# The routing of the last groups laid between the first expert tiles, and one of four penalties made by ScalarE

## The chip, the core and the metric

The kernel runs on one core of one Trainium2 chip. The metric is the device time of one execution in microseconds. The kernel before takes 767.23 us, the median of three runs from 766.66 to 767.75.

## What is computed

The input x has 128 graphs of 128 nodes of 128 features; adj gives each pair of nodes one of five edge types (0 is no edge).

```python
def gnn(hidden, adj, a0, a1, a2, a3):
    e0, e1, e2, e3 = (leaky_relu(einsum('bid,bjd->bij', hidden * a, hidden), 0.2) for a in (a0, a1, a2, a3))
    alpha = where(adj == 1, e0, -9e15)
    ...                                    # adj == 2, 3, 4 choose e1, e2, e3
    return matmul(softmax(alpha, -1), hidden)

def ffn(x, gate_w, gate_b, w1, w2, w3):    # 16 experts, hidden width 256
    probs = softmax(x @ gate_w + gate_b)
    top_probs, top_idx = top_k(probs, 2)   # the two weights are then divided by their sum
    expert_out = (silu(x @ w1[e]) * (x @ w2[e])) @ w3[e]
    return sum over the two chosen experts of weight * expert_out

x = x + gnn(layernorm(x), adj, ...)
x = x + ffn(layernorm(x), ...)
```

## The kernel before

**First stage, attention.** The 128 graphs go in 32 groups of four (G = 32). A loop of steps s = -1 to 37 is unrolled by `steps`, and in each step every engine does its own part for several groups at once, by lags: `on(2)` means that in step s the work is for group s - 2. TensorE turns the normalised rows of group s (L995), makes the scores of group s - 1 for all four edge types in one go (L1012) and adds the penalties with an identity matmul (L1016), turns the weights of group s - 2 (L1024) and the new rows of group s - 4 (L1032), makes the weighted sums (L1040), every other step the places of a pair of groups in the experts' lists (L1055 to L1061), and the gates (L1071). ScalarE copies adj to bf16 (L615), scales the turned rows by a0 to a3 (L628), makes the exponentials (L636), the normalised rows (L645) and two copies out of PSUM (L653, L658). VectorE makes four penalties from the bf16 adj, one instruction an edge type (L850, 0 or NEG_INF / SLOPE), takes the maximum over the four types (L776), the new rows (L842), their statistics (L748), the scaled logits, the two best experts (L866, L870), the one-hots and their sums, and from the places the slot of each row (L822 to L834). GpSimd makes the norms with a pow (L552), the second gate weight (L562), and sends each group's rows to their places in `first_list` in HBM by four indirect DMAs (L569, `to_send`).

With `LAST_LAG = 6` the steps 32 to 37 only drain: the last score is in step 32, the last rows are sent in step 37. In step 34 VectorE makes an early list from the counts of the first 26 groups (`early_list`, EARLY = 26), with which the first 36 tiles are known before all groups are routed.

**Second stage, experts, in two passes** (first and second choice). Each pass has 72 tiles of 256 rows. 12 slots (S) hold a tile's rows (`xin`) and a copy of its expert's two first matrices (`we`, in the memory of the attention stage, `late`). SP loads a slot when the tile before in it has been written (`s_z`): the rows (L435) and a copy of the weights (L425). Per tile, TensorE makes gate and up (L1124), turns the next tile (L1138) and makes the output of the tile before (L1148); ScalarE makes silu (L667) and copies the turned tile out of PSUM (L671); VectorE multiplies (L964), in pass 1 normalises the tile two ahead (L969), and adds the weighted output to the rows (L977); GpSimd writes a tile's rows by two indirect DMAs to `second_list` (L581, pass 1) or to the output (L593, pass 2). `tiles` writes the first and last tiles out one by one and loops over the rest; `between(j)` puts other work behind tile j. Here it holds the lists of all tiles (`lists`, VectorE, behind tiles -2 to 6), the table's way through HBM (L684, L687) and one pad of the lists a tile (L676, from tile 4), both on ScalarE's queue.

Four PSUM banks (psT, psE, psO, psL) hold the small results of the attention stage; in the expert stage banks 0 and 1 take the turned tiles (psX) and banks 2 and 3 the outputs (psY), in turns. TensorE's output matmuls wait until the rows of three tiles back have been added:

```python
                    done(pe, s_y, n, u, -3)
                    done(pe, s_hid, n, u, -1)
```

What SP waits for ahead of the first tile is the sends of the first 26 groups and the early list:

```python
            for i in range(SB):
                sp.wait_ge(s_scat[i], len(range(i, EARLY, SB)) * T * 16)
            sp.wait_ge(s_w, 3 * E * 16)
            sp.wait_ge(s_etable, 1)
            for u in range(S):
                load_whole(0, early_word(0, u), u)
```

Of the kernel before, what the change touches and what calls it, by code (L numbers as in the profile page):

```python
# [3 lines left out]


def gnn_then_moe(nc: bass.Bass, x, adj, a0, a1, a2, a3, gate_w, gate_b, w1, w2, w3, out):
# [22 lines left out]
    NEG_INF = -9e15  # L29
# [23 lines left out]
    LAST = 5  # L53

# [23 lines left out]
    with ctx:  # L78
# [6 lines left out]
        def sem(name):  # L85
# [8 lines left out]
        late = sb("late", [P, max((3 * K + 6) * C, S * 2 * UP)])  # L94
        hTa = late[:, (2 * K + 6) * C:(3 * K + 6) * C].rearrange("p (k c) -> p k c", k=K), \
            late[:, 0:K * C].rearrange("p (k c) -> p k c", k=K)
        score = late[:, K * C:(K + 1) * C]
        prob = late[:, (K + 1) * C:(K + 3) * C].rearrange("p (q c) -> p q c", q=2)
        adjt = late[:, (K + 3) * C:(K + 5) * C].bitcast(i32).rearrange("p (q c) -> p q c", q=2)
        adjb = late[:, (K + 5) * C:(K + 6) * C].bitcast(bf16)[:, 0:C]  # L100
        pen = late[:, (K + 6) * C:(2 * K + 6) * C].bitcast(bf16).rearrange("p (q k c) -> p q k c", q=2, k=K)
        identb = sb("identb", [P, P], bf16)
# [3 lines left out]
        norm = sb("norm", [P, 2, 2, T, 2])  # L106
        minus_half = sb("minus_half", [P, 2, T])
# [104 lines left out]
        psX = [bank[0], bank[1]]  # L212
        psY = [bank[2], bank[3]]
# [21 lines left out]
        s_pen = sem("s_pen")  # L235
        s_sel = sem("s_sel")
# [25 lines left out]
        s_e2 = sem("s_e2")  # L262
        s_den = sem("s_den")
# [32 lines left out]
        CONSTS = 10  # L296
# [21 lines left out]
        LAST_LAG = 6  # L318
# [4 lines left out]

        def to_send(s):

            if s < G + 2:
                return range(max(s - 7, 0), max(s - 6, 0))
            return {G + 2: range(0), G + 3: range(G - 5, G - 3), G + 4: range(G - 3, G - 2)}.get(s, range(G - 2, G))
# [39 lines left out]
        def _(sp):  # L368
# [5 lines left out]
            def load_adj(g):  # L374
                wait(sp, s_adjb, g - 1)
                sp.dma_start(adjt[:, g % 2, :].rearrange("p (t d) -> p t d", t=T),
                             adj_v[:, ds(g * T, T), :]).then_inc(s_adj[g % 2], 16)
# [88 lines left out]
            for u in range(S):  # L466
                load_whole(0, early_word(0, u), u)
# [31 lines left out]
        def _(pool):  # L499
# [3 lines left out]
            nc.gpsimd.memset(before[:, :], 0.0).then_inc(s_const, 1)  # L503
            nc.gpsimd.memset(zeroE[:, :], 0.0).then_inc(s_const, 1)
# [24 lines left out]

            def step(s, on):  # L530
                if on(5):
                    g = s - 5
                    wait(pool, s_scat[g % SB], g // SB * (T * 16))
                    pool.wait_ge(s_sh, s + 1)
                    nc.gpsimd.tensor_copy(stage_v(g % SB)[:, :, DEST].bitcast(i32), dest[:, ds(g * T, T)]
                                          ).then_inc(s_dest, 1)
                    nc.gpsimd.tensor_copy(stage_v(g % SB)[:, :, RSTD:SHIFT + 1], norm[:, (s + 1) % 2, 1, :, :]
                                          ).then_inc(s_dest, 1)
                if s < G + 4:
                    ln, b = norms(s), s % 2  # L540
                    wait(pool, s_st1, min(s + 2, G))
                    wait(pool, s_st2, s - 3)
                    nc.gpsimd.tensor_scalar(veps[:, b, ln, :], stats[:, b, ln, :, 2], 1.0 / D, EPS, ALU.mult, ALU.add
                                            ).then_inc(s_ve, 1)
                    wait(pool, s_sh, s + 1)
# [60 lines left out]
        def _(act):  # L606
# [52 lines left out]

            steps(step)  # L660

            def tile(n, u, on):
                w = u % 2
                if on(0):
                    done(act, s_hid, n, u, -2)
# [533 lines left out]
```

## Time and profile before

| | us |
|---|---|
| runs: median, lowest, highest | 767.23, 766.66, 767.75 |
| the profiled execution | 766.9 |
| its span, first to last instruction | 764.7 |
| TensorE matmuls busy | 689.0 (90%) |
| VectorE busy | 517.9 (68%) |
| GpSimd busy | 531.6 (70%) |
| ScalarE busy | 385.3 (50%) |
| mean granted TensorE clock, share of full | 0.976 |

The span begins with the first instruction on the core and ends with the last; 2.2 us of the execution lie around it. A busy time is the time in which the engine had an instruction in work; it says nothing of whether the others waited for it. The attention steps fill the span up to some 306 us, the drain goes to 331 us, pass 1 of the experts to 540 us and pass 2 to the end.

### The profile page before, as it was taken

To read this page: it belongs to the slowest core of one execution; us is meant where nothing else is said; L and a number is where in the kernel's file an instruction comes from. 1 tells how busy PE (TensorE), PEld (TensorE's weight loads), DVE (VectorE), ACT (ScalarE), POOL (GpSimd) and SP (SyncE) were. 2 spreads that over 40 slices of the span, in tenths; PEclk is the share of its full clock that TensorE was granted. 3 is DMA by queue.
4 is the path that set the end of the run, shared out by engine and by line. 5 is a ranking of instruction groups with operands and counts; after the bars stand their busy time and mean duration, and the time that the engine had idled before them with its cause. 6 is when DMAs were issued, how large, how long until landed. Compare 5 with 4: busy or idle time off the path is not lost.

```text
span 764.7 us, 17656 instructions
## 1 busy us (share of the span) xinstructions
PE 689.0 (90%) x4422; PEld 563.3 (74%) x4423; DVE 517.9 (68%) x1770; ACT 385.3 (50%) x947; POOL 531.6 (70%) x668
## 2 busy tenths in 40 slices
PE   4788888888888889679999999999999999999991
PEld 2455555555555556569999999999898999999991
DVE  3889999999999999766655655655444444444441
ACT  5888888888888885223333333333233333333330
POOL 4245888778878877677777776766666666666663
PEclk9999999999999999679999999999999999999996
DMA  6233444443322211087999987675798776778820
GB/s 178 64 96 112 126 125 128 129 132 91 95 88 88 84 44 38 19 250 190 294 295 297 298 259 240 223 244 173 230 310 265 228 246 218 236 239 256 251 92 0
DMA packets 127460, 133.26 MB, mean 174 GB/s; under 512 B 16362, under 2 KB 98545, under 8 KB 127378
## 3 DMA queue, kind: packets, MB, share of 16 engines
q1 hardware_dynamic: 107008, 94.66, 41.1%
q0 software_dynamic: 15616, 34.38, 13.4%
q10 hardware_dynamic: 4754, 3.25, 1.5%
q8 instruction: 36, 0.59, 0.3%
q14 instruction: 46, 0.38, 0.2%
HBM read 52.28 MB, written 41.19 MB: 122 GB/s over the span
## 4 chain that ended last, share of the span: by engine, by line
PE 55%; ACT 21%; issue 12%; POOL 8%; DVE 1%; DMA 0%; POOLq 0%; ACTq 0%; DVEq 0%
PE psS L1124 25%; PE bank L1148 13%; ACT late L628 9%; POOL out_dram L593 8%; ACT late L636 6%; PE bank L1040 5%; ACT h L645 4%; PE bank L1071 4%; PE bank L1138 3%; ACT probT L653 2%; PE bank L995 2%; PE psS L1012 1%; PE bank L1059 1%; DMA X<-in_x_dram 0%; ACT hT L626 0%
## 5 line engine op out<-in xcount | busy, mean ns | idle before, releaser
L1124 PE MATMUL psS<-xT,late 128*128 128x256 f32 (+1 forms) x1280 | 246.5, 340 | 2.1 <-ACT xT L671 1.5
L964 DVE TENSOR_TENSOR hid<-silu,psS 128x512 f32<-128x512 f32 x144 | 99.1, 688 | 169.7 <-PE psS L1124 161.1
L1124 PEld LDWEIGHTS psS<-xT,late 128*128 128x128 f32 x1280 | 199.3, 192 | 18.8 <-issue 1.8
L593 POOL DMA_INDIRECT out_dram<-xin x144 | 141.6, 983 | 67.2 <-issue 60.6
L667 ACT ACTIVATE silu<-psS 128x512 f32<-128x512 f32 x144 | 86.0, 597 | 200.6 <-PE psS L1124 199.2
L581 POOL DMA_INDIRECT second_list<-xin x144 | 143.4, 996 | 52.4 <-issue 47.5
L569 POOL DMA_INDIRECT first_list<-stage,slot x128 | 133.2, 1041 | 50.0 <-issue 37.1
L1148 PE MATMUL bank<-wts,hid 128*128 (+1 forms) x1152 | 152.4, 275 | 0.7 <-issue 0.7
L1148 PEld LDWEIGHTS bank<-wts,hid 128*128 128x128 f32 x1152 | 140.0, 192 | 1.0 <-issue 1.0
L1012 PE MATMUL psS<-late,hT 128*128 128x512 f32 x256 | 117.6, 602 | 2.9 <-ACT late L628 2.8
L977 DVE SCALAR_TENSOR_TENSOR xin<-bank,xin 128x128 f32<-128x128 f32 x288 | 87.2, 344 | 28.9 <-PE bank L1148 28.2
L671 ACT ACTIVATE xT<-bank 128x256 f32<-128x256 f32 x144 | 55.5, 385 | 76.7 <-PE bank L1138 75.2
L1012 PEld LDWEIGHTS psS<-late,hT 128*128 128x128 f32 x256 | 46.8, 193 | 49.2 <-issue 46.3
L776 DVE TENSOR_REDUCE late<-psS 128x512 f32<-128x2048 f32 x32 | 73.0, 2281 | 7.8 <-PE psS L1016 7.7
L628 ACT ACTIVATE late<-bank,acol 128x512 f32<-128x512 f32 x128 | 77.3, 694 | 0.0
L1040 PE MATMUL bank<-h,probT 128*128 128x128 f32 x256 | 38.0, 293 | 28.4 <-ACT probT L653 28.4
L552 POOL TENSOR_TENSOR norm<-veps,minus_half 128x8 f32<-128x8 f32 (+1 forms) x37 | 62.0, 1674 | 0.0
L1040 PEld LDWEIGHTS bank<-h,probT 128*128 128x128 f32 x256 | 31.8, 195 | 36.0 <-ACT probT L653 36.0
L1138 PE MATMUL bank<-ident,xin 128*128 128x128 f32 x288 | 55.3, 274 | 1.0 <-DVE xin L969 1.0
L645 ACT ACTIVATE h<-X,norm 128x128 f32<-128x128 f32 x128 | 52.9, 498 | 2.5 <-POOL norm L556 2.5
L636 ACT ACTIVATE late<-late,negmax 128x128 f32<-128x128 f32 x128 | 50.0, 416 | 5.5 <-DVE negmax L807 5.5
L1138 PEld LDWEIGHTS bank<-ident,xin 128*128 128x128 f32 x288 | 39.3, 142 | 10.7 <-DVE xin L969 1.1
(154 smaller groups left out, 806.9 us busy)
## 6 DMA issues: line engine op xcount, KB each, us to landing
late<-wts SPq DMA_DIRECT2D x160, 256.0 KB, 3.0
xin<-second_list SPq DMA_DIRECT2D x48, 262.0 KB
X<-in_x_dram SPq DMA_DIRECT2D x32, 256.0 KB, 2.9
late<-in_adj_dram SPq DMA_DIRECT2D x32, 256.0 KB, 3.5
xin<-first_list SPq DMA_DIRECT2D x48, 134.0 KB
xin<-second_list SPq DMA_DIRECT2D x48, 131.0 KB
wts<-in_L_ffn_w_dram SPq DMA_DIRECT2D x48, 128.0 KB
xin<-first_list SPq DMA_DIRECT2D x48, 67.0 KB
```

The costliest lines, as they stand in the source:

```text
L569: pool.indirect_dma_start(first_list[:, :], bass.IndirectOffsetOnAxis(ap=slot[:, g % SB, t:t + 1], axis=0), stage_v(g % SB)[:, t, :], None ...
L581: pool.indirect_dma_start(second_list[:, :], bass.IndirectOffsetOnAxis(ap=xin[:, u, k, SLOT1:SLOT1 + 1].bitcast(i32), axis=0), xin[:, u, k ...
L593: pool.indirect_dma_start(out_rows[:, :], bass.IndirectOffsetOnAxis(ap=xin[:, u, k, DEST:DEST + 1].bitcast(i32), axis=0), xin[:, u, k, 0:D ...
L628: last = nc.scalar.activation(hTa[s % 2][:, k, :], psT[:, :], ACT.Copy, scale=acol[:, k:k + 1])
L636: last = nc.scalar.activation(prob[:, p, c], prob[:, p, c], ACT.Exp, bias=negmax[:, p, t:t + 1], accum_out=rowsum[:, p, t:t + 1])
L964: v.tensor_tensor(hid[:, w, :], silu[:, w, :], psU[w], ALU.mult).then_inc(s_hid[u % TURNS], 1)
L977: last = v.scalar_tensor_tensor(at, psY[1 - w][:, t * D:(t + 1) * D], xin[:, k, t, GATE[r]:GATE[r] + 1], at, ALU.mult, ALU.add)
L1012: mm(psS[:, t, :], hT[:, g % 2, t * D:(t + 1) * D], hTa[g % 2][:, :, t * D:(t + 1) * D], start=True, stop=False)
L1040: last = mm(psO[:, c], probT[:, c], h[:, g % HB, c], start=True, stop=True)
L1124: last = mm(out[:, c * W2 + rows.start:c * W2 + rows.stop], at[:, half * H + c * P:half * H + (c + 1) * P], xT[:, w, rows], start=True, st ...
L1138: last = nc.tensor.transpose(psX[1 - w][:, t * P:(t + 1) * P], xin[:, k, t, ROW:ROW2], ident[:, :])
L1148: last = mm(psY[1 - w][:, t * D:(t + 1) * D], hid[:, 1 - w, at:at + P], wts[:, ds(e[t] * EW + (UP + c * D), D)], start=(c == 0), stop=(c = ...
```

## The change

The steps end with step 32 (`LAST_LAG = 1`). What was left of the last groups is written out by hand: some of it behind the steps, the rest in `last_groups(j)`, behind tile j of pass 1, on TensorE, VectorE and GpSimd, and in `table_and_pads(j)` on ScalarE. The parts of the step became functions of the group or pair (`turn_weights`, `places_taken`, `gates`, `scale`, `top`, `choices`, `route`, `new_rows`, `second_stats`, `norms_of`, `places_and_norms`, `second_gate`, `send`); their instructions are the ones of before. For the last two pairs the ratio of the two gates is a pow on GpSimd (base e) in place of an exponential on ScalarE. The early list is made in step 32, and its count has a place in psL. The attention stage's memory moves behind the weight slots 0 to 2 (FREE = 3), so that these can be filled earlier; slot 3 waits for the last weights to be turned. psX and psY become halves of one bank each (psT and psO), and TensorE's output matmuls wait for the rows of two tiles back. ScalarE normalises the tiles of pass 1 in VectorE's place. The lists of all tiles come behind tiles 12 to 20, the pads from tile 17 on, two a tile, the table behind tiles 21 and 24. In the attention steps the penalty of edge type 1 is a Square on ScalarE: (2^28 x adj - 2^28)^2, subtracted with a negative identity; the other three are 0 or 2^56. SP loads adj when the Square, not the copy, of two groups back is done.

```diff
-    NEG_INF = -9e15
+    ROOT = 2.0 ** 28
+    SQUARES = 1
+    FREE = 3
+    LISTS = 12
+    PADS = LISTS + 5
...
-        psX = [bank[0], bank[1]]
-        psY = [bank[2], bank[3]]
+        psX = [psT[:, 0:W2], psT[:, W2:2 * W2]]
+        psY = [psO[:, 0:W2], psO[:, W2:2 * W2]]
...
-        CONSTS = 10
+        CONSTS = 12
-        LAST_LAG = 6
+        LAST_LAG = 1
...
             for u in range(S):
+                if u == FREE:
+                    sp.wait_ge(s_probTp, G)
                 load_whole(0, early_word(0, u), u)
...
+            def ratio(j):
+                pool.wait_ge(s_gap, j + 1)
+                wait(pool, s_g2, j - 1)
+                nc.gpsimd.tensor_tensor(e2[:, j % 2, :], euler[:, :], gap[:, j % 2, :], ALU.pow).then_inc(s_e2p, 1)
             steps(step)
+            places_and_norms(G - 4)
+            norms_of(G + 1)
+            places_and_norms(G - 3)
+            norms_of(G + 2)
+            places_and_norms(G - 2)
+            second_gate(G // 2 - 3)
+            send(G - 6)
+            norms_of(G + 3)
+            places_and_norms(G - 1)
+            send(G - 5)
+            def last_groups(j):                     # GpSimd
+                if j == 1:
+                    ratio(G // 2 - 2)
+                if j == 5:
+                    ratio(G // 2 - 1)
+                    second_gate(G // 2 - 2)
+                    send(G - 4)
+                if j == 6:
+                    send(G - 3)
+                if j == 8:
+                    second_gate(G // 2 - 1)
+                    send(G - 2)
+                if j == 9:
+                    send(G - 1)
-            tiles(pool, first_out, 0, 0)
+            tiles(pool, first_out, 0, 0, 1, last_groups)
...
                     nc.scalar.activation(adjb, adjt[:, s % 2, :], ACT.Copy).then_inc(s_adjb, 1)
+                    wait(act, s_S, s - 1)
+                    for k in range(SQUARES):
+                        last = nc.scalar.activation(pen[:, s % 2, k, :], adjt[:, s % 2, :], ACT.Square,
+                                                    scale=ROOT, bias=shift[:, k:k + 1])
+                    last.then_inc(s_squares, 1)
...
+                if on(2) and r == 0:                # ScalarE, tile
+                    k = (u + 2) % S
+                    wait_in(act, n, u, 2)
+                    for t in range(2):
+                        last = nc.scalar.activation(xin[:, k, t, ROW:ROW2], xin[:, k, t, 0:D], ACT.Identity,
+                                                    scale=xin[:, k, t, RSTD:RSTD + 1], bias=xin[:, k, t, SHIFT:SHIFT + 1])
+                    last.then_inc(s_xn[k % TURNS], 1)
...
             def table_and_pads(j):
+                if j == -2:
+                    weights(G - 1)
+                    ratio(G // 2 - 3)
+                if j == -1:
+                    turned_weights(G - 1)
+                if j == 0:
+                    turned_rows(G - 2)
+                if j == 3:
+                    turned_rows(G - 1)
...
-                    for k in range(K):
-                        last = v.tensor_scalar(pen[:, s % 2, k, :], adjb, float(k + 1), NEG_INF / SLOPE,
+                for k in range(SQUARES, K):
+                    last = v.tensor_scalar(pen[:, g % 2, k, :], adjb, float(k + 1), ROOT * ROOT,
                                                ALU.not_equal, ALU.mult)
...
+            def last_groups(j):                     # VectorE
+                if j == -1:
+                    second_stats(G - 2)
+                    scale(G - 4)
+                    logits(G - 4)
+                    route(G // 2 - 3)
+                if j == 0:
+                    inverse_sums(G - 1)
+                    new_rows(G - 1)
+                    top(G - 4)
+                if j == 1:
+                    second_stats(G - 1)
+                    scale(G - 3)
+                    logits(G - 3)
+                if j == 2:
+                    top(G - 3)
+                    choices(G // 2 - 2)
+                if j == 3:
+                    scale(G - 2)
+                    logits(G - 2)
+                if j == 4:
+                    top(G - 2)
+                if j == 5:
+                    route(G // 2 - 2)
+                if j == 6:
+                    scale(G - 1)
+                    logits(G - 1)
+                if j == 7:
+                    top(G - 1)
+                    choices(G // 2 - 1)
+                if j == 9:
+                    route(G // 2 - 1)
+                if j >= LISTS:
+                    lists(j - LISTS - 2)
...
+            def last_groups(j):                     # TensorE
+                if j == -1:
+                    turn_weights(G - 1)
+                if j == 0:
+                    weighted_sums(G - 1)
+                    turn_new_rows(G - 2)
+                    pe.wait_ge(s_scaled, G - 3)
+                    places_taken(G // 2 - 3)
+                    gates(G - 3)
+                    pe.wait_ge(s_x1, G)
+                if j == 1:
+                    turn_new_rows(G - 1)
+                if j == 3:
+                    places_taken(G // 2 - 2)
+                    gates(G - 2)
+                if j == 6:
+                    gates(G - 1)
+                if j == 8:
+                    places_taken(G // 2 - 1)
...
-                    done(pe, s_y, n, u, -3)
+                    done(pe, s_y, n, u, -2)
```

## Rows read from the trace of the kernel before

**Rows 1.** Time in stretches 310 to 320 us: engines' busy us, granted clock, DMA share, GB/s
```profile
310.00:320.00 10.00, 6.74 (x38) 5.93 (x36) 6.48 (x46) 1.89 (x4) 7.11 (x16) 0.54 0.09 29
```

**Rows 2.** Timeline, TensorE, from the last full step to the first expert tile
```profile
296.19 1.16 PE L1040 MATMUL bank<-h,probT 128*128 128x128 f32 x8 [0.25 <-ACT probT L653]
...
309.50 0.63 PE L1024 MATMUL bank<-ident,late 128*128 128x128 f32 x4 [3.13 <-DVE stage L842]
...
331.72 3.46 PE L1124 MATMUL psS<-xT,late 128*128 128x256 f32 x8 [0.47 <-ACT xT L671]
```

**Rows 3.** Chain of waits: start us, us; matmuls of tiles 1, 11, turn of 21
```profile
335.87 1.99 PE psS L1124 x8
...
364.62 1.73 PE psS L1124 x8
...
392.12 0.22 PE bank L1138 x2
```

**Rows 4.** Timeline, ScalarE and VectorE, one attention step: start us, us, engine, line, operation
```profile
241.13 0.65 ACT L615 ACTIVATE late<-late 128x512 bf16<-128x512 int32 x1
...
243.30 0.60 ACT L626 ACTIVATE hT<-bank 128x512 f32<-128x512 f32 x1 [1.53 <-PE bank L995]
...
244.78 0.88 DVE L850 TENSOR_SCALAR late<-late 128x512 bf16<-128x512 bf16 x4
```

**Rows 5.** DMA issues: KB each, median us to landing (last two in 285 to 350)
```profile
X<-in_x_dram SPq DMA_DIRECT2D x32, 256.0 KB, 2.9
...
late<-wts SPq DMA_DIRECT2D x12, 256.0 KB, 3.5
...
first_list<-stage,slot POOLq DMA_INDIRECT x35, 2.4
```

**Rows 6.** Timeline, GpSimd and VectorE's end of the early list, first row load of SP
```profile
304.90 0.96 POOL L569 DMA_INDIRECT first_list<-stage,slot  x1 [0.30 <-issue]
...
323.87 0.26 DVE L896 CAST etable_i<-bank 1x128 int32<-1x128 f32 x1
...
325.00 0.39 SPq L435 DMA_DIRECT2D xin<-first_list  x1
```

**Rows 7.** Timeline, one routing: ScalarE's scaling, places, VectorE's hits and new rows, the send
```profile
284.97 1.65 ACT L645 ACTIVATE h<-X,norm 128x128 f32<-128x128 f32 x4
...
288.37 0.55 PE L1059 MATMUL bank<-onehot,ones 128*128 128x224 bf16 x7
...
307.35 0.42 DVE L822 TENSOR_TENSOR hit<-bank,onehot 128x256 f32<-128x256 f32 x1
...
308.24 1.12 DVE L842 SCALAR_TENSOR_TENSOR stage<-bank,rinv,X 128x128 f32<-128x128 f32 x4
...
309.15 1.11 POOL L569 DMA_INDIRECT first_list<-stage,slot  x1 [0.82 <-POOL stage L562]
...
309.39 0.75 DVE L748 BATCH_NORM_STATS2 stats<-stage 128x6 f32<-128x256 f32 x2
```

**Rows 8.** Groups of instructions by form: line, operation, count, busy us, mean ns, idle before
```profile
L552 POOL TENSOR_TENSOR norm<-veps,minus_half 128x4 f32<-128x4 f32 x10 | 10.6, 1055 | 0.0
...
L552 POOL TENSOR_TENSOR norm<-veps,minus_half 128x8 f32<-128x8 f32 x27 | 51.4, 1904 | 0.0
...
L964 DVE TENSOR_TENSOR hid<-silu,psS 128x512 f32<-128x512 f32 x144 | 99.1, 688 | 169.7 <-PE psS L1124 161.1
...
L667 ACT ACTIVATE silu<-psS 128x512 f32<-128x512 f32 x144 | 86.0, 597 | 200.6 <-PE psS L1124 199.2
```

**Rows 9.** Timeline, GpSimd's and SP's queue: a send, a list written, slots reloaded
```profile
323.41 1.11 POOL L569 DMA_INDIRECT first_list<-stage,slot  x1 [0.53 <-issue]
...
374.86 0.99 POOL L581 DMA_INDIRECT second_list<-xin  x1 [0.30 <-issue]
...
366.34 0.38 SPq L435 DMA_DIRECT2D xin<-first_list  x1
...
379.63 0.38 SPq L435 DMA_DIRECT2D xin<-first_list  x1
```

More of the change, by code:

```diff
@@ L630, in step @@
                 if on(2):
[L631 to L639 removed]
+                    weights(s - 2)
                 if on(-1):
@@ new lines, in new_rows @@
+            def new_rows(g):
+                dve.wait_ge(s_O, g + 1)
+                dve.wait_ge(s_rinv, g + 1)
+                wait(dve, s_scat[g % SB], g // SB * (T * 16))
+                for t in range(T):
+                    last = v.scalar_tensor_tensor(stage_v(g % SB)[:, t, 0:D], psO[:, t * D:(t + 1) * D],
+                                                  rinv[:, g % 2, t:t + 1], X[:, g % XQ, t * D:(t + 1) * D],
+                                                  ALU.mult, ALU.add)
+                last.then_inc(s_x1, 1)
@@ L782, in step @@
[L782 removed]
+                    inverse_sums(s - 3)
                 if on(-1):
[L784 to L789 removed]
@@ L872, in step @@
[L872 to L885 removed]
+                    logits(s - 5)
@@ L1075, in _ @@
-            steps(step)
-            pe.wait_ge(s_before, G // 2)
-            pe.wait_ge(s_hit, G // 2)
-            mm(psL[:, 0:TOP * E], ones[:, :], before[:, :], start=True, stop=True).then_inc(s_count, 1)
+                if on(2):
+                    turn_weights(s - 2)
+                if on(4):
+                    turn_new_rows(s - 4)
+                if on(2):
+                    weighted_sums(s - 2)
+                if pair(s, 5) is not None and s < G:
+                    places_taken(pair(s, 5))
@@ new lines, in weighted_sums, with places_taken @@
+            def weighted_sums(g):
+                pe.wait_ge(s_probT, g + 1)
+                for t in range(T):
+                    c = slice(t * D, (t + 1) * D)
+                    last = mm(psO[:, c], probT[:, c], h[:, g % HB, c], start=True, stop=True)
+                last.then_inc(s_O, 1)
+            def places_taken(j):
+                pe.wait_ge(s_oh, j + 1)
+                wait(pe, s_before, j)
+                wait(pe, s_hit, j)
+                LE = TOP * E
+                at = psL[:, AT:AT + T2 * LE].rearrange("p (t e) -> p t e", e=LE)
+                oh = onehot[:, j % 2, :, :]
+                mm(at, unit[:, :], base[:, :].unsqueeze(1).to_broadcast([P, T2, LE]), start=True, stop=False)
+                mm(at, lower[:, :], oh, start=False, stop=False)
+                for t in range(T2 - 1):
+                    n = T2 - 1 - t
+                    mm(at[:, t + 1:, :], ones[:, :], oh[:, t:t + 1, :].to_broadcast([P, n, LE]),
+                       start=False, stop=False)
+                mm(at, ones[:, :], before[:, :].unsqueeze(1).to_broadcast([P, T2, LE]), start=False, stop=True
+                   ).then_inc(s_cum, 1)
@@ new lines, in gates @@
+            def gates(g):
+                pe.wait_ge(s_x1T, g + 1)
+                pe.wait_ge(s_gwc, 1)
+                wait(pe, s_scaled, g)
+                wait(pe, s_hit, max(g - 1, 0) // 2)
+                if g + 5 == EARLY + 6:
+                    pe.wait_ge(s_before, EARLY // 2)
+                    at = AT + T2 * TOP * E
+                    mm(psL[:, at:at + E], ones[:, :], before[:, 0:E], start=True, stop=True).then_inc(s_ecount, 1)
+                for t in range(T):
+                    c = (g % 2 * T + t) * E
+                    last = mm(psL[:, c:c + E], x1T[:, t * D:(t + 1) * D], gwc[:, :], start=True, stop=True)
+                last.then_inc(s_L, 1)
```

520 lines of the change are left out of this document (257 added, 263 removed).

## The prediction

> **What bounds the kernel now.** I read the span in 40 slices first. From slice 17 on TensorE is at 9 tenths nearly everywhere and no other engine is, so the expert tiles go at TensorE's pace. Slices 15 and 16 are the hole: in 310 to 320 us TensorE works two thirds of the time at a granted clock of 0.54 [rows 1], which is 1.2 GHz for nearly all of it. The timeline shows why. After the last full attention step the remaining groups drain one after the other; TensorE had stood idle 3.13 us [rows 2] before the clock fell, and the first expert matmuls took 3.46 us [rows 2] where tile 11's take 1.73 [rows 3]. From tile 1 to tile 11 the chain of waits needs 364.62 - 335.87 = 28.75 us [rows 3], 2.84 a tile with the slow first. So the change goes after the hole, and there are two things to ask of it: how early can the tiles start, and can GpSimd, which sends the last groups and also writes each tile's rows, follow an earlier start.
>
> In the attention steps the chain goes back and forth between TensorE and ScalarE. ScalarE still waits 1.53 us for TensorE before it reads the turned rows [rows 4].
>
> **The change part by part: the penalty.** VectorE saves one of four instructions, 0.88 / 4 = 0.22 us a step [rows 4], and isn't on the chain: nothing. ScalarE gains a Square. The trace has none; the nearest row is its int32 to bf16 copy of the same size, 0.65 us [rows 4], and two of these are the upper bound (a Square has a bias pointer, the copy none). It stands right after that copy, so it lies in the 1.53 us wait: no cost, and if that cover were gone 0.65 x 32 = 21 us. The Trainium skill (ScalarE: Activation LUTs, Rules for kernel authors) says multiplications belong on VectorE, which is up to three times faster in bf16. The trace agrees on the sizes (0.22 against 0.65); by that rule the sum would be 21 us worse, and only the wait speaks against it. The two added memsets on GpSimd run while the first x load is in flight (2.9 us [rows 5]): nothing.
>
> **The start of the tiles.** Tile 0 needs the first 26 groups in the list. The last send of group 25 is issued at 304.90 and lands 2.4 us later [rows 5, 6]: 307.3. SP's first row load comes 0.87 us after its last condition (324.13 to 325.00 [rows 6]): 308.2. It lands after 2.4 to 3.5 us; I take the load of x, 2.9, as it also goes from memory to SBUF [rows 5]: 311.1. ScalarE now normalises the tile, and does so ahead of the weights of group 31: half of a row of four scalings, 1.65 [rows 7], 311.9; then the weights, four such pieces, 313.5. TensorE turns them: four transposes take 0.63 [rows 2], twice that at the low clock, which I expect as TensorE has then been idle some 4 us: 314.8. Tile 0's gate and up matmuls take 3.46 at the low clock [rows 2] and I let the clock return with their end, as before: 318.2. Then tile 1's turn (0.22), the weighted sums 1.16 [rows 2], the turn of group 30 (0.63) and the places of pair 13 (0.55 for seven of ten matmuls [rows 7], 0.9 in all): 321.1. From VectorE's hits to GpSimd's send it is 309.15 - 307.35 = 1.8 [rows 7]: group 26 goes out at 322.9, where it went at 309.15. VectorE goes on with 0.89 to the end of the routing (307.35 to 308.24), tile 0's product 0.69 [rows 8], reciprocals and new rows 1.3 [rows 7]: 324.1. For these new rows TensorE waits, as tile 0's output goes to the same bank. So tile 1 starts at 324.1, against 335.87: **11.8 us earlier**.
>
> **Between tiles 1 and 11** TensorE takes on a turn of four (0.6), two places (0.9 each) and two gates of eight matmuls (I take 0.9 each, under the weighted sums' 1.16): 4.2. VectorE's additions (maxima, one-hots, a routing of 0.89 every few tiles) run while TensorE is in the next tile, whose product is needed a tile later still; without that cover each would cost its own time. Tile 11 would start at 324.1 + 28.75 + 4.2 = 357.0, against 364.62: 7.6 earlier.
>
> **GpSimd is late next.** Group 27's send stands behind the norms of group 31, and these behind VectorE's statistics in tile 1: 324.1 + 2.84, its output added (0.6, as half of the four new rows), the statistics 0.75 [rows 7] = 328.3. The norms (pow 1.06 [rows 8], three small ones; 1.8) and two copies with the issue (0.9): 331.0, against 323.41 [rows 9]. What follows in its queue up to the end of tile 9's scatter took 374.86 + 0.99 - 323.41 = 52.4 [rows 9], all of it back to back. The order is new, the work is not: twenty sends and twenty scatters. New are two pows in place of ScalarE's exponentials, unknown with this base; the bounds are 1.06 and 1.9 of the norm's pows, and I take 1.9 as it has the same 8 columns [rows 8]; and one more pair's second gate with its wait of 0.82 [rows 7]; two copies fall out (0.5). Together 4.3. Tile 9's scatter ends at 331.0 + 52.4 + 4.3 = 387.7 in place of 375.85.
>
> Tile 21 takes the slot of tile 9. Before, its load was issued 3.8 us after that scatter [rows 9], landed 2.9 later, took 0.6 to normalise (two instructions like the new rows' four) and was ready at 383.1; TensorE came for it at 392.12 [rows 3], 9 us of cover. Now it is ready at 387.7 + 3.8 + 2.9 + 0.83 = 395.2, and TensorE would have come at 357.0 + 1.73 + 9 x 2.84 = 384.3. So the cover is gone: TensorE waits, and turns tile 21 **3.1 us later than before**. It waits for tile 20 too (ready two groups of DMAs, 7.7 us, sooner: 387.5, wanted at 381.4). Both waits are longer than the 3.13 us of [rows 2], so I add one fall of the clock, 3.46 - 1.73 = 1.7. After that a tile takes TensorE 2.84 and GpSimd 2 x 1.29 = 2.58 (374.86 against the pace of [rows 9]), so no more is lost.
>
> **Steady tiles.** The normalisation moves to ScalarE in pass 1: 0.83 a tile, into the 200.6 / 144 = 1.39 us that ScalarE stands idle ahead of each silu [rows 8]. The output matmuls wait for the addition of two tiles back, not three: VectorE makes it before the product that they need anyway or just behind it, while the gate and up matmuls (1.73) run. Later lists and two pads a tile: tile 36 needs them, and GpSimd's queue is slower. All nothing, with their covers named.
>
> **Sum.** 766.9 of the profiled execution + 3.1 + 1.7 = 771.7; the median of the runs is 0.3 above that execution, so **772.0 us**. Bounds: landings 2.4 to 3.5 (-1.0, +1.2), scatter to load 3.8, up to 6.0 (366.34 for tile 15, against 375.85 - 6 x 2.58 = 360.37 for the end of tile 3's scatter [rows 9]; +2.2), pows 1.06 (-1.7), clock at full in the first tile (-2.4) or low twice (+1.7). Forecast's own range 766 to 777.
>
> **Rivals.**
> - *TensorE-bound, faster.* GpSimd's lateness is absorbed at tile 21: 766.9 - 7.6 = 759.3. For it: 11.8 us at the start are solid, and the waits for routing may be shorter than I count. Against: GpSimd and the loads would have to be 395.2 - 384.3 = 11 us sooner at tile 21 than I add up; it decides from there, as later tiles have more cover. Chance 0.28.
> - *ScalarE-bound in tiles 17 to 32, slower.* Its 1.39 us of idle time must hold 0.83 and two pads, each an issue as SP's 0.39 [rows 6] and a load of a register that may take as long again: 1.6 to 2.4 in all, 0.2 to 1.0 too much. If 0.7 a tile shows, 16 x 0.7 = 11: 783. It decides when silu comes later than its product can bear. Against: that product is used a tile later. Chance 0.09.
> - *Square not hidden.* As ScalarE's copy on the chain: 772.0 + 21 = 793, if something else already fills the wait. Against: the wait of 1.53 [rows 4]. Chance 0.05. The Trainium skill (ScalarE: Activation LUTs, Table sets: the hidden batching unit) has a switch to another set of functions at about 2.66 us; were Square in another set than the exponential, two switches a step would come to an estimated 170 us, and the copy of [rows 4] shows no load beside it.
>
> **Chances.** Forecast 0.58, of which 0.14 within 0.2% (about what a measurement here can tell from no change) and 0.02 below; TensorE-bound 0.28, of which 0.01 within. Faster 0.29, same 0.15, slower 0.42 + 0.09 + 0.05 = 0.56. The range 759 to 781 leaves out the Square, the lower part of the TensorE-bound case and the worst of ScalarE.
>
> **What would show it.** Right: group 26's first send near 323, tile 1 near 324, GpSimd without a gap from 331 to 388, TensorE idle some 5 us ahead of tiles 20 and 21 with row loads issued just before, low clock there, and steps of 9 us as before. Wrong: tile 21 reached by 386 without a wait; a table load in each step, or no idle time left ahead of ScalarE's read of the turned rows; ScalarE without idle time in tiles 17 to 32.

## The result, and the profile after

The changed kernel takes 775.26 us (median of six runs, 774.13 to 775.92), the kernel before 766.74 on the same chip: a ratio of 1.0108, 95% interval 1.0095 to 1.0121. It is slower by 8.5 us; forecast were 772.0. The profiled execution has a span of 773.6 us against 764.7.

First the stretches of 10 us of the changed kernel (stretch, its length, busy us of TensorE, its weight loads, VectorE, ScalarE and GpSimd with the number of instructions, granted clock, DMA share, GB/s):

```profile
310.00:320.00 10.00, 7.41 (x43) 6.24 (x43) 2.64 (x12) 7.17 (x20) 2.23 (x7) 0.70 0.60 186
320.00:330.00 10.00, 8.67 (x48) 7.65 (x47) 5.75 (x27) 3.79 (x9) 5.69 (x8) 0.83 0.77 234
...
380.00:390.00 10.00, 6.49 (x23) 5.10 (x22) 2.23 (x8) 1.75 (x4) 7.56 (x9) 0.71 0.39 126
390.00:400.00 10.00, 7.34 (x28) 5.44 (x27) 1.97 (x5) 3.68 (x9) 7.56 (x9) 0.67 0.83 259
...
410.00:420.00 10.00, 8.69 (x53) 7.59 (x53) 3.62 (x9) 5.13 (x13) 7.59 (x8) 1.00 1.02 339
420.00:430.00 10.00, 9.50 (x60) 8.39 (x60) 4.11 (x10) 5.79 (x16) 7.56 (x9) 1.00 1.02 328
430.00:440.00 10.00, 9.13 (x57) 7.90 (x55) 3.47 (x10) 4.74 (x13) 7.56 (x9) 1.00 1.03 353
440.00:450.00 10.00, 10.00 (x61) 9.08 (x62) 4.81 (x12) 6.10 (x15) 7.69 (x8) 1.00 0.85 277
```

The hole of [rows 1] is smaller and earlier, and two new ones stand where the kernel before had none: 380 to 400 us, with the clock at 0.71 and 0.67, and 410 to 440 us, with the clock at full and only some 9 us busy in 10. To size them I follow the turns of the tiles. TensorE's timeline after (a turn is the two transposes L1321; L1307 is gate and up):

```profile
311.13 0.69 PE L1321 MATMUL bank<-ident,xin 128*128 128x128 f32 x2 [4.38 <-ACT xin L740]
313.58 3.07 PE L1307 MATMUL psS<-xT,late 128*128 128x256 f32 x8
321.90 2.94 PE L1307 MATMUL psS<-xT,late 128*128 128x256 f32 x8 [1.33 <-DVE stage L922]
...
377.47 0.38 PE L1321 MATMUL bank<-ident,xin 128*128 128x128 f32 x2
384.69 0.69 PE L1321 MATMUL bank<-ident,xin 128*128 128x128 f32 x2 [3.51 <-ACT xin L740]
387.17 3.75 PE L1307 MATMUL psS<-xT,late 128*128 128x256 f32 x8
392.74 0.42 PE L1321 MATMUL bank<-ident,xin 128*128 128x128 f32 x2 [1.82 <-ACT xin L740]
395.15 3.75 PE L1307 MATMUL psS<-xT,late 128*128 128x256 f32 x8 [0.82 <-issue]
398.70 0.63 PE L1321 MATMUL bank<-ident,xin 128*128 128x128 f32 x2
...
405.63 0.38 PE L1321 MATMUL bank<-ident,xin 128*128 128x128 f32 x2
...
444.60 0.38 PE L1321 MATMUL bank<-ident,xin 128*128 128x128 f32 x2
```

and of the kernel before, the turns of tiles 21, 24 and 36:

```profile
391.96 0.38 PE L1138 MATMUL bank<-ident,xin 128*128 128x128 f32 x2
...
400.48 0.38 PE L1138 MATMUL bank<-ident,xin 128*128 128x128 f32 x2
...
434.57 0.38 PE L1138 MATMUL bank<-ident,xin 128*128 128x128 f32 x2
```

Tile 1 starts 321.90 instead of 335.87 [rows 3], and tile 19 is still 8.8 us ahead (377.47 against 386.28). Tile 21 is 0.8 late, tile 24 5.15 late, tile 36 10.0 late. From there to the end of pass 1 nothing changes; pass 2 begins 10.7 late, and behind its last turn some 1.5 us less are left than before. So there are two losses: 14.0 us between tiles 19 and 24, and 4.9 us between tiles 24 and 36 (39.0 us for twelve tiles instead of 34.1).

The first is told by the chain of waits to the turn of tile 21 (start us, us, what):

```profile
384.55 0.99 POOL second_list L630
385.60 0.25 issue
385.85 2.61 DMA second_list<-xin
...
388.65 0.44 SPq L412
389.33 2.41 DMA xin<-first_list
391.76 0.49 ACT xin L740
...
392.74 0.42 PE bank L1321 x2
```

GpSimd issues the writes of tile 9, they land, SP reloads the slot, ScalarE normalises, TensorE turns. GpSimd's own rows, groups 26 and 27 going out and the two pows:

```profile
320.72 1.11 POOL L578 DMA_INDIRECT first_list<-stage,slot  x1 [0.83 <-DVE slot L914]
...
330.96 1.09 POOL L578 DMA_INDIRECT first_list<-stage,slot  x1 [0.50 <-POOL stage L545]
...
338.44 1.71 POOL L595 TENSOR_TENSOR e<-euler,gap 128x8 f32<-128x8 f32 x1
350.38 1.69 POOL L595 TENSOR_TENSOR e<-euler,gap 128x8 f32<-128x8 f32 x1
```

The second loss shows on ScalarE, whose timeline around 425 us is typical (ACTq is its queue; L746 a pad's issue, L740 the normalisation):

```profile
423.13 0.38 ACT L734 ACTIVATE xT<-bank 128x256 f32<-128x256 f32 x1
423.39 0.87 ACT L740 ACTIVATE xin<-xin 128x128 f32<-128x128 f32 x2
424.08 1.88 ACTq L746 DMA_DIRECT2D second_list<-padding  x2
426.07 0.60 ACT L730 ACTIVATE silu<-psS 128x512 f32<-128x512 f32 x1 [1.81 <-issue]
```

The idle time ahead of silu ends with "issue", not with a matmul: ScalarE was still busy in its queue with two pads. The chain of waits at tile 24 shows what hangs on that (L745 the load of a pad's register, L746 its issue, L734 the copy of the turned tile, L1307 gate and up):

```profile
404.69 0.51 ACTq L745
...
405.23 0.15 ACTq L745
...
405.58 0.34 ACTq L746
...
406.04 0.04 ACT silu L730
...
406.53 0.39 ACT xT L734
...
407.04 1.99 PE psS L1307 x8
```

One pad holds the queue for 1.24 us (404.69 to 405.93), then come silu and, right behind it, the copy that the next gate and up wait for. The stretch around 425 us has a DMA share of 1.02, though, so the pads' bytes are a second suspect, and rows that come late from GpSimd a third.

In the attention steps the Square is there, and the wait behind it is shorter than the 1.53 us of [rows 4] but not gone:

```profile
241.10 0.63 ACT L689 ACTIVATE late<-late 128x512 bf16<-128x512 int32 x1
241.62 0.72 ACT L692 ACTIVATE late<-late,shift 128x512 bf16<-128x512 int32 x1
243.26 0.60 ACT L702 ACTIVATE hT<-bank 128x512 f32<-128x512 f32 x1 [0.92 <-PE bank L1146]
```

### The profile page after: what moved, and what is told of

Same layout as the page of the kernel before. It is cut to its first block, busy times and chain, and to the rows that moved or that the text cites. A ratio compares the mean times of both kernels' runs of the same rounds, so it can differ in the third digit from the quotient of the medians.

```text
span 773.6 us, 17684 instructions
## 1 busy us (share of the span) xinstructions
PE 694.1 (90%) x4422; PEld 565.1 (73%) x4423; DVE 478.0 (62%) x1594; ACT 458.0 (59%) x1121; POOL 530.7 (69%) x672
## 3 DMA queue, kind: packets, MB, share of 16 engines
q10 hardware_dynamic: 4754, 3.25, 1.4%
## 4 chain that ended last, share of the span: by engine, by line
PE 36%; POOL 10%; issue 8%; DMA 1%; ACTq 1%; DVE 0%; ACT 0%; POOLq 0%; SPq 0%; DVEq 0%
PE psS L1307 22%; PE bank L1331 11%; POOL out_dram L642 6%; PE bank L1321 3%; POOL first_list L578 2%; POOL second_list L630 2%; DMA second_list<-xin 0%; DMA xin<-first_list 0%; POOL e L595 0%; ACTq L745 0%; DMA out_dram<-xin 0%; ACTq L746 0%; POOLq L642 0%; ACT xT L734 0%; ACT xin L740 0%
## 5 line engine op out<-in xcount | busy, mean ns | idle before, releaser
L1307 PE MATMUL psS<-xT,late 128*128 128x256 f32 (+1 forms) x1280 | 251.8, 344 | 6.6 <-issue 4.4
L1307 PEld LDWEIGHTS psS<-xT,late 128*128 128x128 f32 x1280 | 202.0, 194 | 25.3 <-issue 7.4
L630 POOL DMA_INDIRECT second_list<-xin x144 | 141.4, 982 | 53.4 <-issue 49.5
L1331 PE MATMUL bank<-wts,hid 128*128 (+1 forms) x1152 | 154.9, 278 | 2.0 <-DVE xin L1128 2.0
L1331 PEld LDWEIGHTS bank<-wts,hid 128*128 128x128 f32 x1152 | 142.3, 194 | 2.8 <-issue 2.6
L734 ACT ACTIVATE xT<-bank 128x256 f32<-128x256 f32 x144 | 55.1, 383 | 67.8 <-PE bank L1321 66.7
L740 ACT ACTIVATE xin<-xin 128x128 f32<-128x128 f32 x144 | 62.6, 484 | 13.1 <-DMA xin<-first_list 13.1
L1321 PE MATMUL bank<-ident,xin 128*128 128x128 f32 x288 | 56.1, 277 | 9.7 <-ACT xin L740 9.7
L1321 PEld LDWEIGHTS bank<-ident,xin 128*128 128x128 f32 x288 | 39.6, 144 | 20.8 <-ACT xin L740 8.5
```

Source lines behind the costliest of these rows:

```text
L630: pool.indirect_dma_start(second_list[:, :], bass.IndirectOffsetOnAxis(ap=xin[:, u, k, SLOT1:SLOT1 + 1].bitcast(i32), axis=0), xin[:, u, k ...
L1307: last = mm(out[:, c * W2 + rows.start:c * W2 + rows.stop], at[:, half * H + c * P:half * H + (c + 1) * P], xT[:, w, rows], start=True, st ...
L1321: last = nc.tensor.transpose(psX[1 - w][:, t * P:(t + 1) * P], xin[:, k, t, ROW:ROW2], ident[:, :])
L1331: last = mm(psY[1 - w][:, t * D:(t + 1) * D], hid[:, 1 - w, at:at + P], wts[:, ds(e[t] * EW + (UP + c * D), D)], start=(c == 0), stop=(c = ...
```

## The experiments

All ratios are to the kernel before. Unless said otherwise an experiment is the changed kernel with the edit shown. "Tile 9 written" and "tile 21 turned" are times (us) in the profiled execution: the end of GpSimd's writes and the start of TensorE's turn.

| | median us | ratio, 95% interval | tile 9 written | tile 21 turned | tiles 24 to 36, us each |
|---|---|---|---|---|---|
| changed kernel | 775.3 | 1.0108 (1.0095 to 1.0121) | 386.8 | 392.7 | 3.25 |
| pads spread | 771.7 | 1.0077 (1.0049 to 1.0105) | 386.5 | 392.2 | 2.89 |
| normalised by VectorE | 776.8 | 1.0134 (1.0117 to 1.0151) | 386.3 | 391.9 | 3.25 |
| thin pads | 775.8 | 1.0118 (1.0101 to 1.0134) | 386.7 | 392.4 | 3.16 |
| two pows more | 779.5 | 1.0167 (1.0151 to 1.0184) | 390.4 | 396.3 | 3.20 |
| early pair | 770.1 | 1.0052 (1.0030 to 1.0073) | 381.3 | 387.2 | 3.19 |
| early pair, pads spread | 767.5 | 1.0004 (0.9992 to 1.0016) | 380.9 | 386.5 | 2.90 |
| late sends | 763.0 | 0.9952 (0.9935 to 0.9968) | 369.9 | 383.3 | 3.39 |
| late sends, pads spread | 762.6 | 0.9948 (0.9931 to 0.9966) | 369.0 | 381.9 | 3.11 |
| all three | 756.5 | 0.9858 (0.9841 to 0.9874) | 364.5 | 378.0 | 3.25 |

**Is it the pads?** One first-list pad a tile, the second list's in pass 2:

```diff
-                for e in range(2 * (j - PADS), 2 * (j - PADS) + 2):
-                    if 0 <= e < E:
-                        pad(0, first_list, ROW, e)
-                    if E <= e < 2 * E:
-                        pad(1, second_list, ROW2, e - E)
+                if 0 <= j - PADS < E:
+                    pad(0, first_list, ROW, j - PADS)
+            def second_pads(j):                     # between the tiles of pass 2
+                if 0 <= j - TILES < E:
+                    pad(1, second_list, ROW2, j - TILES)
...
```

> The changed kernel took 775.3 us, and its tiles 24 to 36 ran at 3.26 us instead of 2.84: 4.8 us lost there, in the stretch in which ScalarE issues two pads a tile. Here the first list's 16 pads go one a tile behind tiles 17 to 32, and the second list's 16 one a tile behind tiles 0 to 15 of pass 2. Theory A (the pads on ScalarE's queue make silu late): the 4.8 us come back, 770.5, with turns of tiles 24 to 36 at 2.84 to 2.9 apart. Rival B (rows come late because GpSimd frees the slots late): no change, 775.3, tiles 24 to 36 still at 3.2 or more. Rival C (the DMA engines, at a share of 1.02 in 410 to 440 us, are full): also back, to 770.5 or so, as 2.1 MB of pads leave this stretch; the next kernel tells A and C apart.

Measured: 771.7, tiles 24 to 36 at 2.89. Tile 36 comes 4.8 us sooner, as expected, 4.3 of it between tiles 24 and 36; 3.6 us are left at the end, of which the border to pass 2, longer by 0.5 us, explains a part. Rival B is out: tile 9 is written when it was, and the loss is gone.

**Or ScalarE's other new work?** From tile 16 on VectorE normalises again:

```diff
-                if on(2) and r == 0:                # ScalarE
+                if on(2) and r == 0 and isinstance(n, int) and n * S + u < 14:
...
+                if on(2) and r == 0 and not (isinstance(n, int) and n * S + u < 14):     # VectorE, as before
...
+                    v.tensor_scalar(xin[:, k, t, ROW:ROW2], xin[:, k, t, 0:D], xin[:, k, t, RSTD:RSTD + 1],
+                                    xin[:, k, t, SHIFT:SHIFT + 1], ALU.mult, ALU.add)
```

> The changed kernel, but tiles 16 to 71 of pass 1 are normalised by VectorE again, as before the change; two pads a tile stay on ScalarE's queue. Theory A (ScalarE's own work is too much for a tile): with 0.87 us a tile less on ScalarE most of the 4.8 us come back: 770.5 to 772. Rivals B (rows late from GpSimd) and C (DMA engines full): nothing changes for rows or transfers, 775.3.

Measured: 776.8 and 3.25 us a tile, no change. I had expected most of it back, so theory A fell in the form I gave it. ScalarE's timeline shows why it need not fall as a whole:

```profile
422.69 0.38 ACT L734 ACTIVATE xT<-bank 128x256 f32<-128x256 f32 x1
423.40 2.07 ACTq L746 DMA_DIRECT2D second_list<-padding  x2
425.57 0.60 ACT L730 ACTIVATE silu<-psS 128x512 f32<-128x512 f32 x1 [2.51 <-issue]
```

Nothing is between xT and silu but the pair of pads, and silu waits 2.51 us for its own queue. While ScalarE normalised, the queue could already go ahead with the first pad (424.08, when L740 had run 0.69 of its 0.87 us). So with silu, the copy and two pads alone ScalarE is full, 0.60 + 0.38 + 2.5 us where the pair holds it that long. Whether they hold it because the DMA engines are full was open.

**The pads on SP's queue**, two behind each load of tiles 24 to 39:

```diff
+            for j in range(2 * S, EARLY_TURNS * S):
+                sp.wait_ge(s_z[j % S], j // S * 32)
...
+                load_whole(0, early_word(0, j), j % S)
+                pads(2 * (j - 2 * S))               # two register loads and DMAs; the same behind tiles 36 to 39
```

> The changed kernel with the pads taken from ScalarE's queue to SP's, two behind each load of tiles 24 to 39, with the same bytes in about the same stretch (398 to 440 us). Taking the normalisation from ScalarE left tiles 24 to 36 at 3.25 us, spreading the pads brought them to 2.89; so it is the pads, either by the time they hold ScalarE's queue (2.0 us a pair in that run, with silu waiting behind) or by their bytes in DMA engines that are full. Theory A (ScalarE's queue): tiles 24 to 36 at 2.84 to 2.95, 770.5 to 772. Rival C (bytes): tiles at 3.2 as before, 775.

Measured: 796.5 (ratio 1.0375, 1.0358 to 1.0392), tiles 24 to 36 at 4.33, neither. SP became the bound, as its queue shows:

```profile
425.42 0.41 SPq L439 DMA_DIRECT2D xin<-first_list  x1
426.19 0.50 SPq L429 DMA_DIRECT2D late<-wts  x1
427.46 1.49 SPq L485 DMA_DIRECT2D first_list<-padding  x2
429.59 0.41 SPq L439 DMA_DIRECT2D xin<-first_list  x1
```

A load of a tile and two pads take 4.2 us of it, more than a tile's 2.84, while the DMA share was 0.73 and 0.71 in 420 to 440. As a test of A against C it failed, but it says that a pair of pads holds a queue for over 2 us where the DMA engines are not full.

**Thin pads.** Pads spread, plus this a tile, whose 32 bytes nobody reads:

```diff
+                    row = act.value_load(padrow[0:1, 1, j - PADS:j - PADS + 1], min_val=0, max_val=ROWS - P)
+                    act.dma_start(scratch[ds(row, 1), :], padding[0:1, 0, 0:8]).then_inc(s_thin, 16)
```

> The kernel with the pads spread (771.7 us, tiles 24 to 36 at 2.89), plus one thin pad a tile behind tiles 17 to 32 on ScalarE's queue: the same load of a register and the same issue, but one row of 32 bytes to a place that nothing reads. So ScalarE's queue holds two issues a tile again, without the bytes of the second list's pads. Theory A (the time a pad holds ScalarE's queue): tiles 24 to 36 at 3.2 to 3.3 again, 775. Theory C (the bytes in the DMA engines): they stay at 2.9, 771.7. In between if a pad's hold depends on its number of rows.

Measured: 775.8, tiles at 3.16 (405.61 to 443.50). What ended ScalarE's waits in 402 to 440 us (total us, times, longest), thin pads first, then the kernel with the pads spread:

```profile
ACT silu L733 <- issue: 10.8, 6, 2.3
```

```profile
ACT silu L730 <- issue: 1.3, 3, 0.6
```

So 32 bytes do what 131 KB did, and the DMA share was 0.96 in both stretches from 410 to 430. It is the time that a pad holds ScalarE's queue; the bytes are no more than the rest, 3.16 to 3.25.

**GpSimd, from both sides.** First more work, behind tile 8:

```diff
                 if j == 8:
+                    for k in range(2):
+                        nc.gpsimd.tensor_tensor(spare[:, k, :], euler[:, :], euler[:, :], ALU.pow)
                     second_gate(G // 2 - 1)
```

> The changed kernel with two more pows of 8 columns on GpSimd ahead of the second gates of the last pair (results unused), 1.69 us each by the changed kernel's trace. Theory (GpSimd's queue sets when tile 9's slot is free, and so when tile 21 can start): the end of tile 9's writes moves from 386.8 to 390.2, the turn of tile 21 by as much, and the end by 3.4 us: 778.7. Rival (the later loss in tiles 24 to 36 has a limit of its own, as full DMA engines would be, and absorbs what comes ahead of it): tile 21 moves by 3.4 us but tile 36 by less than 1, 775.3 to 776. Rival (TensorE or VectorE sets the time): nothing moves, 775.3.

Measured: 779.5 (+4.2). Tile 9 is written 3.6 us later, tiles 21 to 24 turn 3.6 later, tile 36 3.0 later. So what GpSimd does ahead of tile 9's writes reaches tile 24 one for one; the two profiled spans differ by 3.1 us (776.7 and 773.6), the medians by 4.2, and what the last 1 us is stays open. Then less: groups 26 and 27 are routed before the first tile, and both sent ahead of the norms of group 31:

```diff
-            norms_of(G + 2)                         # GpSimd
-            places_and_norms(G - 2)
             second_gate(G // 2 - 3)
             send(G - 6)
+            norms_of(G + 2)
+            places_and_norms(G - 2)
+            send(G - 5)
             norms_of(G + 3)
             places_and_norms(G - 1)
-            send(G - 5)
```

with `scale(G - 4)` and `route(G // 2 - 3)` on VectorE, the ratio on ScalarE and `places_taken(G // 2 - 3)` on TensorE moved ahead of the tiles in the same way.

> The changed kernel, but the places, ratio and routing of groups 26 and 27 are made between the last step and the first tile, in the 4 us in which TensorE waits for the first rows, and GpSimd sends both groups ahead of the norms of group 31. Theory (GpSimd's queue, late by the 14 us it stood idle before group 26's send, sets tiles 20 to 22): group 26's first send near 312.5 in place of 320.7, group 27's near 319 in place of 331, the end of tile 9's writes near 378 in place of 386.8, the turn of tile 21 near 384 in place of 392.7; with the pads' 4.8 us kept, 766 to 768. Rival (the wait returns at once in another place, as the pads then meet more tiles in the full DMA engines): 771 to 775. Rival (the start itself gets later, as TensorE and VectorE do the routing ahead of tile 0): tile 1 later than 321.9.

Measured: 770.1, 2 us less gained than expected. Group 26 goes out at 313.19, group 27 at 320.93, tile 9 is written at 381.3; the start got better, not worse (tile 1's matmuls at 319.80). Of the 10 us by which group 27 goes out sooner 5.6 arrive at tile 9, as the norms and copies of group 31 (2.4 us) now stand behind it and GpSimd's queue has gaps of 0.5 and 1.7 us at the first writes of tile 0.

> The kernel of the run above with the first list's pads one a tile and the second list's in pass 2. Theory: both gains add, 766 to 768 less 3.6 (as measured for the pads alone): 762 to 764.5, faster than the kernel before (767.2). Rival (with tile 21 on time no more than one of the two shows): 766 to 768.

Measured: 767.5, level with the kernel before. I had expected 762 to 764.5: the run above missed by 2 to 4 us, and the pads brought 2.6 us instead of 3.6.

**GpSimd's order.** The same work, with four sends moved:

```diff
                 if j == 5:
                     ratio(G // 2 - 1)
                     second_gate(G // 2 - 2)
-                    send(G - 4)
-                if j == 6:
-                    send(G - 3)
                 if j == 8:
                     second_gate(G // 2 - 1)
-                    send(G - 2)
-                if j == 9:
-                    send(G - 1)
+                if j in (6, 12, 17, 22):
+                    send(G - 4 + (6, 12, 17, 22).index(j))
...
```

First on top of the two edits above:

> The kernel with groups 26 and 27 routed early and the pads spread (767.5 us), with the sends of groups 28 to 31 moved from behind tiles 5, 6, 8, 9 to behind tiles 6, 12, 17 and 22. Theory (GpSimd's queue is back to back from 334 to 392 us there, and four sends of 5.1 us come before tile 9's writes, while later tiles have 0.26 us more of slack each): the wait ahead of tiles 20 to 23 shrinks from some 13 us in all to 9, the end by 3 to 5 us: 763 to 764.5, faster than the kernel before. Rival (the waits return one by one behind each later send, and each costs a fall of the clock): 766 to 769.

Measured: 756.5, far better than either. TensorE's turns of tiles 19, 21, 22 and 24 there:

```profile
372.36 0.38 PE L1318 MATMUL bank<-ident,xin 128*128 128x128 f32 x2
...
378.04 0.38 PE L1318 MATMUL bank<-ident,xin 128*128 128x128 f32 x2
...
380.88 0.38 PE L1318 MATMUL bank<-ident,xin 128*128 128x128 f32 x2
...
387.13 0.44 PE L1318 MATMUL bank<-ident,xin 128*128 128x128 f32 x2 [0.41 <-ACT xin L737]
```

5.68 and 2.84 apart, so 2.84 a tile up to tile 23; the first wait is the 0.41 us ahead of tile 24. The granted clock was 1.00 in every stretch from 320 to 387 us. Then alone, and with the pads spread:

> The changed kernel with nothing altered but the place of GpSimd's sends of groups 28 to 31: behind tiles 6, 12, 17 and 22 in place of 5, 6, 8 and 9. Theory (GpSimd's order of work, not its sum, makes tiles 20 to 23 wait): three of four sends of 5.1 us no longer lie ahead of tile 9's writes, which end near 371 in place of 386.8; tiles 20 to 22 turn 2.84 apart, tile 22 near 386 in place of 398.7. Some of it comes back as waits of later tiles, and the pads' 4.8 us stay: 765 to 768. Rival (the gain of 11 us of the last kernel came from groups 26 and 27 being routed early): 772 or more.

> The run above with the pads spread. Theory: less 3.6 us, as for the pads alone, 761.5 to 764; the distance to 756.5 is then what the early routing of groups 26 and 27 is worth, 5 us, as tile 9's turn was 5.1 us earlier with it (343.1 against 348.2). Rival (early routing is worth nothing once the sends are late): 756 to 757.

Measured: 763.0 and 762.6. The late sends alone bring 12.3 us and make the changed kernel faster than the one before, by more than the 765 to 768 expected; tile 9 is written at 369.9 and tile 22 turned at 386.30, as expected. The early pair is worth 6.1 more (762.6 to 756.5). The pads are worth 0.3 here, within the noise, not 3.6, so that 762.6 lies in the range forecast for it only because the late sends alone were faster than forecast: tile 36 is 3.6 us sooner with them spread (429.50 against 433.11), but GpSimd writes tile 60 at 515.4 against 516.2, and pass 2, which waits for GpSimd's writes, starts 0.6 us sooner. From tile 22 on GpSimd's writes follow one another without a gap, 2.57 us a tile, in both; there it is the bound to the end of the pass, and what TensorE saves is waited for again.

**The Square.** Undone in the changed kernel, and put alone into the kernel before:

```diff
-    SQUARES = 1                                     # changed kernel
+    SQUARES = 0
-                wait(sp, s_squares, g - 1)
+                wait(sp, s_adjb, g - 1)
...
+                    nc.scalar.activation(pen[:, s % 2, 0, :], adjt[:, s % 2, :], ACT.Square,     # kernel before
+                                         scale=ROOT, bias=shift[:, 0:1]).then_inc(s_squares, 1)
-                    for k in range(K):
+                    for k in range(1, K):
```

> The changed kernel with the Square undone: VectorE makes all four penalties, SP loads adj behind the copy to bf16 again. Theory (the Square is hidden): 775.3, within 0.5 us; the last score of the steps at the same time as in the changed kernel, or up to 0.3 us later, as that is how much earlier the changed kernel's steps ended than those of before. Rival (part of the Square's time lies on the chain): faster, by up to 0.65 us a step, 21 us.

> The kernel before with the Square alone: ScalarE makes the penalty of edge type 1 behind its copy, VectorE the other three, the penalties subtracted with a negative identity, SP loads adj behind the Square. Theory (hidden in ScalarE's wait for the turned rows): no change, within 0.5 us of 767.2. Rival (part of it on the chain): up to 0.65 us a step, 21 us slower. Rival (VectorE's saving of 0.22 us a step counts): up to 7 us faster.

Measured: 779.7 (1.0153, 1.0123 to 1.0183) and 769.6 (1.0035, 1.0022 to 1.0047). Both miss the "no change within 0.5 us" that was expected. The first can't be read at its end: at tile 24 it is 0.3 us behind the changed kernel, then ScalarE waits 2.8 us for one load of rows, and the clock falls once more (0.66 in 410 to 420 us). At the end of the steps the two agree: the last score matmul begins at 300.77 without the Square and 301.13 with it in the changed kernel, 301.08 and 301.34 in the kernel before. In the steps the Square costs 0.3 us. The rest of both arises later, 4 us behind tile 24 in the first, 2 us in the second, there mostly at the border of the passes (tile 72 at 542.3 against 540.7). Why it does so is left open, and with it what the Square does to the whole time: taken out of the changed kernel it cost 4.4 us, put into the kernel before 2.5.

## Why the prediction came out as it did

**The Square** was costed at nothing, in a wait of 1.53 us. It takes 0.72 us, 0.92 of the wait is left, and it costs 0.3 us in the steps; the 2.5 us that the kernel before lost with it are not explained. The Trainium skill (ScalarE: Activation LUTs, Rules for kernel authors) would have multiplications on VectorE; the rows agree on the price (0.72 against 0.68 for VectorE's three), yet with the wait as cover 0.3 us came of it in the steps. No table load stands in the steps. The one ahead of tile 0's silu has a row of 1.28 us, and from the end of the activation before it to silu's start 1.31 us passed (314.42 to 315.73). The Trainium skill (ScalarE: Activation LUTs, What ACT_TABLE_LOAD costs) has about 1.28 us for the load too, but 2.66 for a whole switch; here the measured 1.31 decides.

**The start** was right in its order and forecast 2.2 us too late: first row load 307.68 (308.2 forecast), group 26 out at 320.72 (322.9), tile 1 at 321.90 (324.1). The clock came back later than I let it: tile 1's matmuls took 2.94 us, nearly tile 0's 3.07, at a clock of 0.83 in that stretch. Of the 14.0 us gained at tile 1, 8.7 are left at the turn of tile 11 (354.64 against 363.34), where 7.6 were forecast: the routing between the tiles took 5.3 us, not 4.2.

**GpSimd** was right almost to the number: group 27 out at 330.96 (331.0), tile 9 written at 386.84 (387.7), pows of 1.7 (1.9). For group 27 that was luck: tile 1 began 2.2 us earlier than forecast, and from there to the end of the statistics it took 6.1 us (321.90 to 327.97), not 4.2, at the low clock.

**Tile 21** was forecast 3.1 us late and is 0.8 late. From the end of tile 9's writes to the reload it took 2.5 us, not the 3.8 of [rows 9], where SP still had other loads to issue (377.67 and 378.40), and the load landed in 2.4 instead of 2.9. **The waits** came at tiles 20 to 22, but the fall of the clock came twice, not once (3.75 us for the gate and up of tiles 20 and 21 each), and tile 22 was turned 3.9 us late as well. Up to tile 24 the sum is 5.15 us late, against 3.1 + 1.7 = 4.8: right in size by two errors that cancel.

**Steady tiles** is the step that failed: "Later lists and two pads a tile: ... All nothing, with their covers named." Tiles 24 to 36 lost 4.9 us, and spreading the pads gave 4.3 of them back. The nothing stood against a sum in the prediction itself: among the rivals I had the normalisation and two pads at 1.6 to 2.4 us in 1.39 us of idle time, 0.7 a tile too much over 16 tiles, at a chance of 0.09; it is 0.4 a tile over 12. What I priced at 0.39 for the issue and as much for the register is some 1.25 a pad. My reason against it, that silu's product is used a tile later, looked at the wrong wait. Behind silu in ScalarE's queue stands the copy of the next tile's turn, and gate and up of that next tile wait for it: in all seven late starts from tile 24 to tile 35 they begin 0.10 to 0.13 us after the copy ends (426.94 and 427.04, for one), while the product was still being made (to 427.49). The sign that the prediction names for being wrong, ScalarE without idle time in tiles 17 to 32, shows in part: from 402 to 440 us silu waited seven times for its own queue (12.5 us in all) and still five times for TensorE (7.2).

**The sum**: 5.15 + 4.9 + 0.7 at the border, less 1.8 behind it, is 8.9 us by the two profiles, where 4.8 were forecast. That 775.3 still lies in the forecast's range of 766 to 777 is in part luck: it holds 4.9 us from a term put at nothing, and 1.8 us came back behind the border that no term of the prediction has. The direction was right because of GpSimd: without the pads' loss the kernel still took 771.7, and with GpSimd's sends moved, pads and all, 763.0. The faster rival was wrong for this kernel, but the late sends show how near it was, with the same work in another order.

## What to carry to other kernels

When an engine that frees slots is the bound, order its work by when each piece is needed: four sends that nobody needed before tile 36 stood ahead of writes that tile 21 waited for, and moving them was worth 12 us, more than the whole change cost. Price a DMA on a computing engine's queue by how long the queue is held, register load included, and not by its issue row or its bytes; here 1.25 us a pad, against a row of 0.34. What that costs depends on the bound beside it: spreading the pads was worth 3.6 us in the changed kernel and 0.3 where GpSimd had become the bound of the pass. A gain at the start arrives at the end only as far as the next bound lets it through: follow one tile's slot round its whole cycle before counting it.

## What was not expected of the hardware

A pad's issue has a row of 0.34 us, but a pair of them with their register loads held ScalarE's queue for 2.51 us, and a pad of 32 bytes in one row slowed the tiles as much as one of 131 KB, within 0.1 us a tile. And TensorE's clock fell twice, some 10 us apart. After 3.51 us without work it was low (0.50 from 385 to 391 us), and tile 20's gate and up took 3.75 us. In the 1.82 us without work behind that it rose, so that tile 21's turn ran at full speed (0.42, at a clock of 1.00 from 392 to 394). Then, after 1.6 us of matmuls, it fell again in the next 0.82 us without work, and tile 21's gate and up took 3.75 once more.
